# A gated feed-forward kernel: first x columns moved to SyncE's queue, warm-up products taken from a small tile that GpSimd fills first

## The diff under test

The first x columns (128 partitions by 256 tokens, 128 KB) are issued by SyncE ahead of the conditioning, and no more by ScalarE, whose queue then begins with the first piece of the up weights. The zero tile shrinks from 128x512 to 128x128 bf16; GpSimd fills it as its first memset in place of VectorE, `unit` second. The warm-up reads the tile four times over by a broadcast for 512 columns. One long warm-up product goes ahead of the products of ones, then 3 long and 3 short (before: 5 and 1), and 1 short in place of 2 behind the first scale product.

```diff
-WARM_LONG, WARM_SHORT, WARM_LAST = 5, 1, 2
+WARM_LONG, WARM_SHORT, WARM_LAST = 3, 3, 1
...
-        warm = sb("warm", [P, BLOCK], BF16)
+        warm = sb("warm", [P, P], BF16)
...
+            sp.dma_start(xt_sb[:, 0, 0, 0:TOK], x_cols[0, :, 0, 0:TOK]).then_inc(xt_first_loaded[0], 16)
             sp.dma_start(cond_norm_sb[:, COND_FIRST[0]], cond_norm_t[:, COND_FIRST[0]]).then_inc(cond_loaded[0], 16)
             sp.dma_start(cond_norm_sb[:, COND_FIRST[1]], cond_norm_t[:, COND_FIRST[1]]).then_inc(cond_loaded[1], 16)
...
+            nc.gpsimd.memset(warm[:, :].bitcast(F32), 0.0).then_inc(warm_ready, 1)
+            nc.gpsimd.memset(unit[:, :], 1.0).then_inc(unit_ready, 1)
             nc.gpsimd.memset(round_bias[:, :], ROUND).then_inc(bias_ready, 1)
             nc.gpsimd.memset(last_round_bias[:, :], ROUND_FP16).then_inc(bias_ready, 1)
-            nc.gpsimd.memset(unit[:, :], 1.0).then_inc(unit_ready, 1)
...
             def warm_up(count, columns):
+                zeros = warm[:, :].unsqueeze(1).to_broadcast([P, columns // P, P])
                 for n in range(count):
-                    nc.tensor.matmul(y_ps[0][:, 0:columns], warm[:, 0:P], warm[:, 0:columns], start=True, stop=True)
+                    nc.tensor.matmul(y_ps[0][:, 0:columns], warm[:, :], zeros, start=True, stop=True)
...
+            pe.wait_ge(warm_ready, 1)
+            warm_up(1, BLOCK)
             pe.wait_ge(unit_ready, 1)
             for k in range(K):
                 nc.tensor.matmul(scale_ps[k][:, 0:P], unit[:, :], unit[:, :], start=True, stop=False)
-            pe.wait_ge(warm_ready, 1)
             warm_up(WARM_LONG, BLOCK)
             warm_up(WARM_SHORT, P)
             scale_product(0)
...
-            act.dma_start(xt_sb[:, 0, 0, 0:TOK], x_cols[0, :, 0, 0:TOK]).then_inc(xt_first_loaded[0], 16)
             for n, (k, columns) in enumerate(FIRST_PIECES):
                 act.dma_start(up_sb[:, 0, k, columns], up_t[:, 0, k, columns]).then_inc(up_first_loaded[n], 16)
...
-            nc.vector.memset(warm[:, :].bitcast(F32), 0.0).then_inc(warm_ready, 1)
```

## The program it belongs to

```python
def act_quant(x):
    scale = 127.0 / jnp.clip(jnp.max(jnp.abs(x), axis=-1, keepdims=True), 1e-05, None)
    return jnp.clip(jnp.round(x * scale), -128.0, 127.0) / scale
def weight_quant(w):
    scale = 1.0 / jnp.clip(jnp.mean(jnp.abs(w)), 1e-05, None)
    return jnp.clip(jnp.round(w * scale), -1.0, 1.0) / scale
# x (16, 256, 256) f32, cond (16, 64), norm_w (256, 64), up_w (2048, 256), down_w (256, 1024)
scale = cond @ norm_w.T + 1.0
ms = jnp.mean(x * x, axis=-1, keepdims=True)
h = x * (scale[:, None, :] * jax.lax.rsqrt(ms + 1e-6))
u = h @ up_w.T
val, gate = jnp.split(u, 2, axis=-1)
h = val * jax.nn.gelu(gate, approximate=False)
y = act_quant(h) @ weight_quant(down_w).T + x
```

## The kernel as it stood

| | |
|---|---|
| profiled execution's own time | 215.43 us |
| span of its trace | 213.6 us |
| TensorE products | 209.8 us busy (98%) |
| VectorE | 178.4 us (83%) |
| ScalarE | 143.4 us (67%) |
| GpSimd | 24.4 us (11%) |
| chain that ended last | TensorE 98% of the span |
| TensorE, 0 to 1 us | 0.00 us busy |
| TensorE, 1 to 2 us | 0.94 us busy |
| TensorE, 2 to 8 us | 6.00 us busy |

### Profiler output for the unedited kernel

How to read it: one execution, slowest core, us unless ns; L and a number is a source line. 1 busy time by engine, 2 the same in 40 slices (tenths; PEclk the granted TensorE clock), 3 DMA queues, 4 the chain that set the end, 5 groups by cost and what they waited for, 6 DMA issues and landing times.

```text
span 213.6 us, 4160 instructions
## 1 busy us (share of the span) xinstructions
PE 209.8 (98%) x1069; PEld 172.0 (81%) x1069; DVE 178.4 (83%) x392; ACT 143.4 (67%) x204; POOL 24.4 (11%) x122
## 2 busy tenths in 40 slices
PE   8999999999999999999999999999999999999994
PEld 3888888788888888888888788888888888878884
DVE  1699999999898939979598877979689795998884
ACT  4369899998657947369476694567753696745631
POOL 1000331002300140001300032000410004000000
PEclk9999999999999999999999999999999999999999
DMA  5992004965496542963449533785229654254565
GB/s 138 364 412 83 2 0 97 287 150 111 98 289 154 152 98 67 253 156 117 98 153 210 141 122 63 252 190 147 62 60 274 151 139 92 69 85 133 175 109 179
DMA packets 75069, 31.69 MB, mean 148 GB/s; under 512 B 64560, under 2 KB 65712, under 8 KB 74928
## 3 DMA queue, kind: packets, MB, share of 16 engines
q1 hardware_dynamic: 74480, 30.88, 54.0%
q10 hardware_dynamic: 576, 0.66, 1.1%
HBM read 19.47 MB, written 12.06 MB: 148 GB/s over the span
## 4 chain that ended last, share of the span: by engine, by line
PE 98%; DVE 0%; issue 0%; POOL 0%; POOLq 0%
PE gate_ps L486 34%; PE val_ps L486 34%; PE y_ps L513 8%; PE gate_ps L431 3%; PE y_ps L431 3%; PE val_ps L431 3%; PE setup_ps L513 2%; PE spare_ps L513 2%; PE setup_ps L486 2%; PE y_ps L418 1%; PE setup_ps L431 1%; PE spare_ps L486 1%; PE spare_ps L431 1%; PE val_ps L599 0%; PE val_ps L584 0%; PE spare_ps L423 0%
## 5 line engine op out<-in xcount | busy, mean ns | idle before, releaser
L617 ACT ACTIVATE gelu<-gate_ps,rs 128x512 f32<-128x512 f32 x58 | 38.8, 676 | 33.4 <-PE gate_ps L486 29.8
L819 DVE TENSOR_TENSOR h<-val_ps,gelu 128x512 f32<-128x512 f32 x57 | 38.8, 680 | 18.1 <-PE val_ps L486 13.3
L626 ACT ACTIVATE h_round<-h,round_bias,quant 128x1024 f32<-128x1024 f32 x28 | 34.9, 1245 | 20.1 <-DVE quant L872 20.0
L486 PE MATMUL val_ps<-up_hi,xs_hi 128*128 128x512 f32 (+1 forms) x108 | 42.7, 395 | 0.0
L486 PE MATMUL gate_ps<-up_hi,xs_hi 128*128 128x512 f32 x108 | 42.0, 389 | 0.0
L486 PE MATMUL gate_ps<-up_hi,xs_lo 128*128 128x512 f32 x108 | 42.0, 389 | 0.0
L486 PE MATMUL gate_ps<-up_lo,xs_hi 128*128 128x512 f32 x108 | 42.0, 389 | 0.0
L486 PE MATMUL val_ps<-up_hi,xs_lo 128*128 128x512 f32 (+1 forms) x108 | 41.9, 388 | 0.0
L486 PE MATMUL val_ps<-up_lo,xs_hi 128*128 128x512 f32 (+1 forms) x108 | 41.9, 388 | 0.0
L636 ACT ACTIVATE h_int<-h_round 128x1024 bf16<-128x1024 f32 x30 | 41.0, 1366 | 0.9
L886 DVE STREAM_TRANSPOSE h_blocks<-h_int 128x512 int32<-128x512 int32 x30 | 33.4, 1112 | 1.3 <-ACT h_int L636 0.9
(11 more groups left out here) (148 smaller groups left out, 251.5 us busy)
## 6 DMA issues: line engine op xcount, KB each, us to landing
block_rows<-h_blocks SPq DMA_DIRECT2D x30, 256.0 KB, 2.2
h_q<-block_rows SPq DMA_DIRECT2D x120, 64.0 KB, 2.6
x_sb<-x_rows SPq DMA_DIRECT2D x8, 512.0 KB, 3.6
xt_sb<-x_cols SPq DMA_DIRECT2D x7, 512.0 KB, 4.6
y_rows<-x_sb SPq DMA_DIRECT2D x14, 256.0 KB, 2.4
up_sb<-up_t SPq DMA_DIRECT2D x3, 512.0 KB, 8.2
down_sb<-down_t SPq DMA_DIRECT2D x1, 1024.0 KB, 11.1
y_rows<-x_sb SPq DMA_DIRECT2D x4, 128.0 KB, 1.8
```

Source lines behind the costliest of these rows:

```text
L486: mm = nc.tensor.matmul(out[:, 0:columns.stop - columns.start], x_part, up_part[:, n, k, columns], start=(m == 0), stop=(m == len(every) - 1))
L617: nc.scalar.activation(gelu[:, gelu_slot(i, j, c), :], pair(i, j, c)[0][:, :], ACT.Gelu, scale=rs[:, j:j + 1]).then_inc(gelu_ready, 1)
L626: nc.scalar.activation(h_round[:, slot, :], h_of(i, j)[:, 0:FF], ACT.Identity, scale=quant[:, j:j + 1], bias=bias[:, :])\
L819: nc.vector.tensor_tensor(rows[:, columns], pair(i, j, c)[1][:, :], gelu[:, gelu_slot(i, j, c), :], ALU.mult)\
```

## Forecast, written ahead of the run

TensorE, busy 98% of the span, was taken to bound the kernel; 215.45 us plus 0.2 for the delayed first real product and a little for idling gave 215.7 us, 8 times in 10 between 214.7 and 216.8 us.

## Measured

Slower: a run takes 0.88% more time than it did.

The changed kernel takes 216.82 us, the median of 7 runs (216.34 to 219.08); the kernel before took 215.45 us, the median of 7 runs beside it (214.71 to 215.73). The ratio is 1.0088, with a 95% interval of 1.0066 to 1.0110: slower by under one per cent, and clear of the noise. The profiled execution of the changed kernel is the longest of its seven, 219.08 us with a span of 217.3 us, 3.65 us over that of before. So it shows more than the usual loss, and the medians say what the change costs as a rule.

What follows compares the result with a forecast made beforehand.

Steps and rivals of the forecast that it cites:

- The conditioning lands later: Head of SyncE's queue: conditioning issued at 1.39 us, 0.64 us later, and landing 2.7 us after that, at about 4.1 us.
- TensorE idles and the first real product starts 0.3 to 0.6 us later: TensorE's start: warm-up ends near 3.3 us, idle until the scale product at 4.1 to 4.2 us; real products 0.3-0.6 us later.
- The rise to 2.4 GHz stays at 6.94 us: TensorE's clock: if the rise stays there, products pushed into fast time cost half, so 0.4 us delay adds about 0.2 us.
- The rival by which the idle stretch postpones the rise: TensorE's start: rise near 9.7 us, 2.7 us later, giving about 217.0 us; chance of slower by over 0.5% was 0.18.
- The weights come 0.4 us sooner: ScalarE's queue: weights, now first, come about 0.4 us sooner, but the first product does not wait for them.
- An earlier warm-up may bring the rise forward: TensorE's start: an earlier full-array warm-up may take back the delay's cost and up to a microsecond more.
- All else is off the path: VectorE: the memset taken off it is off the path; no size given.

## Review

### Why the prediction was wrong

The forecast was 215.7 us, no change, between 214.7 and 216.8 us; measured were 216.82 us, just above that range and a slower kernel. The main cause of the loss is that moving 128 KB of x columns ahead of the conditioning on SyncE's queue makes TensorE stand idle ahead of the first scale product (conditioning times norm weights, which all real products wait for), and that this postpones its rise from 1.2 to 2.4 GHz, on top of the later start of the real work. With that move alone, and the warm-up as before, the kernel took 217.57 us (ratio 1.0114, 1.0083 to 1.0145). With the whole change kept and the idle stretch filled by three more long warm-up products it took 215.85 us (1.0026, 1.0011 to 1.0042) where the change has 1.0088. And with an idle stretch of 1.0 us made in the kernel before, by a shorter warm-up and without touching a transfer, it took 216.28 us (1.0037, 1.0023 to 1.0051).

Point by point:

- **The conditioning lands later: right in kind, mis-sized.** The sum took its issue to move by 0.64 us and the landing to stay at 2.7 us, so 4.1 us in all. The issue moved by 0.44 us only (0.75 to 1.19 us, since issuing the x columns took 0.39 us), but the landing took 3.54 us: it arrived at 4.73 us, 1.28 us later than at 3.45 us. The Trainium skill (DMA: Bandwidth & Descriptors, Queues, rings and completion order) says that SyncE and ScalarE each own one row of rings on the same 16 DMA engines, and that each engine takes the descriptors of a ring in order. That 36 KB behind 128 KB on one row took 0.8 us longer to land than at the head of it agrees with this. The forecast also took the landing for what the scale product waited for in the kernel before. There the chain runs through the six warm-up products to 3.80 us; with a shorter warm-up and the same landing the scale product started at 3.52 instead of 3.73 us, so the landing had 0.2 us to spare.
- **TensorE idles and the first real product starts 0.3 to 0.6 us later: right in kind, mis-sized.** The idle stretch was 1.19 us, from 3.59 to 4.78 us, where the forecast had it from about 3.3 to 4.1 or 4.2 us; the shift was 0.94 us, by the step above.
- **The rise to 2.4 GHz stays at 6.94 us, so that only half of the shift is paid and nothing else: wrong, and this is the step that failed.** The sum had 0.2 us for a delay of 0.4 us, nothing for a later rise, and 0.25 us in all, where 1.37 us were measured. In the changed kernel's profile the rise comes at about 13.4 us, and in all kernels with an idle stretch later than before: about 9.1 us with the queue order alone, 8.8 us with an idle stretch of 2.1 us, 9.5 us with the stretch alone. The Trainium skill (TensorE: Matmul & The Clock Gate, What's actually happening) says of this clock that "the default state is throttled, and activity releases the throttle". Here every kernel runs its first products at 0.43 us to 512 columns and reaches 0.23 us only after a stretch of work, which agrees. The rival by which the idle stretch postpones the rise stood in the prediction, with 217.0 us. It was right in kind, but that its time lies so close to 216.82 us is in part luck: it let the rise come 5.56 us after the idle stretch, at 9.7 us, while the four profiles with such a stretch have it 3.9 to 8.6 us after its end.
- **The weights come 0.4 us sooner: right for their issue, without effect.** It moved from 1.17 to 0.75 us, but the copy to `up_hi` starts at 4.13 us where it started at 4.14 us. Before, ScalarE was busy until then with its table load and a first gelu; now it is free sooner and waits 0.48 us for the first piece, which lands 3.3 us after its issue.
- **An earlier warm-up may bring the rise forward: not seen.** The new warm-up alone, with the queues of before, took 216.13 us (1.0030, 1.0011 to 1.0048), so it costs by itself. With the counts of before in place of its own it took 215.57 us (1.0015, 1.0004 to 1.0025).
- **All else is off the path: right.** The start of the first `val_ps` product on the chain and the time of the same execution go together:

| kernel | idle ahead of the scale product, us | first real product, us | rise at about, us | first `val_ps` product, us | time of that execution, us | difference of the last two |
|---|---|---|---|---|---|---|
| before | none | 5.28 | 6.9 | 12.30 | 215.43 | 203.13 |
| new warm-up, counts of before | none | 5.28 | 7.2 | 12.45 | 215.49 | 203.04 |
| new warm-up alone | none | 5.03 | 8.4 | 12.85 | 216.20 | 203.35 |
| idle stretch alone | 1.00 | 5.06 | 9.5 | 13.32 | 216.46 | 203.14 |
| queue order alone | 0.84 | 6.19 | 9.1 | 13.76 | 216.67 | 202.91 |
| change, shorter warm-up | 2.13 | 6.31 | 8.8 | 13.80 | 217.06 | 203.26 |
| change, stretch filled | none | 6.31 | 9.9 | 14.22 | 217.12 | 202.90 |
| change | 1.19 | 6.22 | 13.4 | 15.79 | 219.08 | 203.29 |

What follows that product takes 202.9 to 203.4 us in every kernel. Nothing was lost or won behind the first 16 us but a few tenths.

The table also gives the price of both moves. In each row the first `val_ps` product is later than before by half the delay of the first real product plus half the delay of the rise, within 0.25 us, since work done ahead of the rise takes about twice its time: for the changed kernel 0.47 + 3.25 = 3.72 us by this sum and 3.49 us in the chain, for the idle stretch alone -0.11 + 1.3 = 1.19 us and 1.02 us. So the price of one half that the forecast used was right, and it had to be paid for the rise too.

What stays open: each kernel has one profile, and the spread of the times suggests that the rise moves between executions of one kernel, so its usual place in each is inferred from the times and not read. An estimate by the sum above, with the first real product where the profile has it: the median loss of the changed kernel, 1.37 us, is that of a rise at about 8.7 us, and with the stretch filled, 0.50 us, that of a rise at about 6.9 us, where it was before. How the loss of the changed kernel divides is known only roughly: the stretch alone costs 0.37%, the late start with the stretch filled 0.26%, which make 0.63% of the 0.88%, within the intervals. Why the new warm-up costs by itself isn't settled; it has no idle stretch ahead of the scale product and a rise at 8.4 us, so an idle stretch is not the only thing that postpones a rise. Where only the queue order was changed, the amount of warm-up was that of before, so there a smaller amount is not the reason; in the run with the idle stretch alone the two go together.

### What to carry to other kernels

A warm-up is there to last until the data comes: where a change moves the landing of the tile that ends it, the length of the warm-up moves with it, and an idle stretch of 1 us ahead of the product that waits for it can cost as much as a late start does (0.37% and 0.26% here). On a queue's head belongs what the longest chain begins with, here 36 KB for a scale product and not the 128 KB that its result is multiplied with; the row to look at is the wait of the first dependent instruction, and the landing has to be taken anew behind a larger transfer, not copied from the head of the queue. A change that shifts work in the slow-clock stretch is judged by several executions, since one profile may show more than twice the loss of the median (3.65 against 1.37 us here).

### What the runs showed of the hardware

- The spread of the times differs from kernel to kernel. That the moment of the rise moves between executions is the likely reason, but it isn't shown, as each kernel has one profile: twelve runs of the new warm-up with the counts of before lie within 0.51 us (215.35 to 215.86), six of the queue order alone within 2.15 us (216.63 to 218.78), seven of the change within 2.74 us (216.34 to 219.08).
- The granted clock doesn't show the slow level here. Windows of the kernel after (stretch, length, busy us and instructions of TensorE products, weight loads, VectorE, ScalarE and GpSimd, granted clock, DMA share, GB/s):

```profile
11.00:13.00 2.00, 2.00 (x6) 1.52 (x6) 1.39 (x4) 1.59 (x4) 0.00 (x0) 1.00 1.04 429
13.00:14.00 1.00, 1.00 (x5) 0.82 (x4) 1.00 (x3) 1.00 (x5) 0.00 (x0) 1.00 1.02 428
14.00:16.00 2.00, 2.00 (x10) 1.64 (x10) 1.72 (x12) 0.80 (x2) 0.00 (x0) 1.00 1.00 401
```

The clock reads 1.00 in all three, yet 2 us touch 6 products at the slow pace and 10 at the fast one. Busy time is 2.00 us in both: the pace from start to start is what to read.
- A transfer's landing depends on what stands ahead of it: 2.7 to 2.8 us for the 36 KB at the head of SyncE's queue and 3.4 to 3.6 us behind 128 KB, in four kernels each.
